# A graph and convolution layer on one core: the two score matmuls of a chunk on separate row groups of the array

## What was changed

The operands of the scores are laid out anew. `score_l` holds its rows twice, at partitions 0 to 15 and 32 to 47; `score_r` is half as wide, with the first 512 nodes at partitions 0 to 15 and the last 512 at 32 to 47. The first matmul of a chunk takes partitions 0 to 31 of both, the second partitions 32 to 63. `s_aug` becomes `s_left`, of which the second copy is written by one more VectorE copy, and `s_right`; they are turned by four transposes of 128 columns and four of 64, and copied to the operands by three ScalarE copies of 64 partitions by 512. In chunk 0 of every batch but the first, 18 convolution passes instead of 12 come ahead of the last message sum of the batch before.

```diff
--- before.py
+++ after.py
@@ -122,11 +122,12 @@
         n_hi = sb("n_hi", [P, N], F32R)
         n_lo = sb("n_lo", [P, N], F32R)
         score_l = sb("score_l", [P, N], F32R)
-        score_r = sb("score_r", [P, N], F32R)
+        score_r = sb("score_r", [P, BANK], F32R)
         s_f = sb("s_f", [P, NC, SOFF])
         s_sq = sb("s_sq", [P, NC, SOFF])
         s_norm = sb("s_norm", [P, NC, 1])
-        s_aug = sb("s_aug", [P, NC // 2, 2, 2, QUAD])
+        s_left = sb("s_left", [P, NC // 2, 2, 2, QUAD])
+        s_right = sb("s_right", [P, NC // 2, 2, QUAD])
         gates = sb("gates", [P, 3 * N])
         g_r = gates[:, 0:N]
         g_z = gates[:, N:2 * N]
@@ -390,11 +391,12 @@
 
             def scores(b, c):
                 if c == 0:
-                    pe.wait_ge(operands_set, 4 * (b + 1))
+                    pe.wait_ge(operands_set, 3 * (b + 1))
                 else:
                     pe.wait_ge(exp_done, b * NC + c)
-                for o, r in zip(banks(ps_s), banks(score_r)):
-                    mm = pe.matmul(o, score_l[:, c * P:(c + 1) * P], r, start=True, stop=True)
+                for h, o in enumerate(banks(ps_s)):
+                    rows = slice(h * QUAD, (h + 1) * QUAD)
+                    mm = pe.matmul(o, score_l[rows, c * P:(c + 1) * P], score_r[rows, :], start=True, stop=True)
                 mm.then_inc(scores_ready, 1)
 
             def sum_messages(b, p, c, first):
@@ -515,8 +517,11 @@
 
                 pe.wait_ge(aug_set, n + 1)
                 for c in range(NC // 2):
-                    mm = pe.transpose(ps_s[:, c * P:(c + 1) * P],
-                                      s_aug[:, c].rearrange("p h q k -> p (h q k)"), ident[:])
+                    pe.transpose(ps_s[:, c * P:(c + 1) * P],
+                                 s_left[:, c].rearrange("p h q k -> p (h q k)"), ident[:])
+                for c in range(NC // 2):
+                    mm = pe.transpose(ps_s[0:2 * QUAD, BANK + c * P:BANK + (c + 1) * P],
+                                      s_right[:, c].rearrange("p h k -> p (h k)"), ident[:])
                 mm.then_inc(aug_ready, 1)
 
             def gate_hn(g, p):
@@ -570,6 +575,8 @@
                         pe.wait_ge(ps_s_left, b + 2)
                     if c in (1, 2, 3, 5):
                         mid = n0 if c == 5 else n1
+                    if c == 0 and not first:
+                        mid = 18
                     if c == 4 and first:
                         mid = n0
                     if first or c not in EARLY:
@@ -766,10 +773,9 @@
             def both_operands(n):
                 act.wait_ge(aug_ready, n + 1)
                 for h in range(2):
-                    for q, operand in enumerate((score_l, score_r)):
-                        row = (2 * h + q) * QUAD
-                        act.copy(operand[0:KROWS, h * N // 2:(h + 1) * N // 2],
-                                 ps_s[row:row + KROWS, 0:N // 2]).then_inc(operands_set, 1)
+                    act.copy(score_l[0:2 * QUAD, h * BANK:(h + 1) * BANK],
+                             ps_s[2 * h * QUAD:2 * (h + 1) * QUAD, 0:BANK]).then_inc(operands_set, 1)
+                act.copy(score_r[0:2 * QUAD, :], ps_s[0:2 * QUAD, BANK:2 * BANK]).then_inc(operands_set, 1)
 
             def c_full(n):
 
@@ -987,7 +993,7 @@
 
 
                 def rows(a, z, right=False):
-                    return s_aug[:, :, :, int(right), a:z]
+                    return s_right[:, :, :, a:z] if right else s_left[:, :, :, 0, a:z]
 
                 def by_half(t):
                     return t.rearrange("p (h c) k -> p c h k", h=2)
@@ -1014,7 +1020,8 @@
                 done(dve.tensor_scalar(rows(6, 9, True), rows(3, 6), -2.0, None, ALU.mult), 9)
                 done(dve.tensor_scalar(rows(9, 12, True), rows(0, 3), -2.0, None, ALU.mult), 10)
                 dve.wait_ge(s_step, at_qlo)
-                dve.tensor_copy(rows(14, 16, True), rows(12, 14)).then_inc(aug_set, 1)
+                dve.tensor_copy(rows(14, 16, True), rows(12, 14))
+                dve.tensor_copy(s_left[:, :, :, 1, 0:KROWS], s_left[:, :, :, 0, 0:KROWS]).then_inc(aug_set, 1)
 
             def y_corners(n, p, k, first):
 
@@ -1335,10 +1342,11 @@
             dve.memset(h_f[:, :, PAD4 + T:], 0.0)
             dve.memset(e2_f[:, 2:4, W1:], 0.0)
             dve.memset(d_f[:, 3, W1:], 0.0).then_inc(pads_set, 1)
-            dve.memset(s_aug[:], 0.0).then_inc(se_zero, 1)
+            dve.memset(s_left[:], 0.0)
+            dve.memset(s_right[:], 0.0).then_inc(se_zero, 1)
             dve.wait_ge(se_zero, 1)
-            dve.memset(s_aug[:, :, :, 0, 14:16], 1.0)
-            dve.memset(s_aug[:, :, :, 1, 12:14], 1.0)
+            dve.memset(s_left[:, :, :, 0, 14:16], 1.0)
+            dve.memset(s_right[:, :, :, 12:14], 1.0)
             dve.memset(bse[:, 3:4], 0.0)
             dve.memset(w_node[:, P + 3:P + 4], 0.0).then_inc(se_zero, 1)
```

## The program it belongs to

```python
s = x @ w_se.T + b_se                       # three numbers for each node
sq = jnp.sum(s * s, axis=-1)
dist = sq[:, :, None] + sq[:, None, :] - 2.0 * jnp.einsum('bnd,bmd->bnm', s, s)
A = jnp.exp(-dist) * mask
msg = jax.nn.relu(x @ w_msg.T + b_msg)
x_nmp = jnp.einsum('bnm,bmd->bnd', A, msg)
# beside it: x_conv, a 1-wide and a 17-wide convolution along the nodes with batch norms
x_in = jnp.concatenate([x_conv, x_nmp], axis=-1)
# a GRU cell of x_in and x (gates r, z, n), then a layer norm of x + its output
```

## Baseline

| what | value |
|---|---|
| time, median of 3 | 402.7 us (402.36 to 402.9) |
| the profiled execution's own time | 402.59 us |
| its span in the trace | 400.8 us |
| TensorE matmuls (PE) busy | 390.0 us (97%), 2202 instructions |
| weight loads (PEld) busy | 327.2 us (82%) |
| VectorE (DVE) busy | 347.1 us (87%) |
| ScalarE (ACT) busy | 254.3 us (63%) |
| GpSimd (POOL) busy | 88.7 us (22%) |
| share of TensorE in the chain that ended last | 94% |
| of it the score matmuls, line 397 | 7% |
| granted TensorE clock, mean | 0.994 |

### Its profile

The page is one execution under the profiler, slowest core; times in us unless marked ns, Lnnn a source line. Parts: engine busy times, 40 slices in busy tenths (PEclk is TensorE's granted clock), DMA queues, the critical chain, the costliest instruction groups (busy, mean ns, idle before and its releaser), DMA issues.

```text
span 400.8 us, 6476 instructions
## 1 busy us (share of the span) xinstructions
PE 390.0 (97%) x2202; PEld 327.2 (82%) x2202; DVE 347.1 (87%) x593; ACT 254.3 (63%) x311; POOL 88.7 (22%) x68
## 2 busy tenths in 40 slices
PE   8999999999999999999999999999999999999991
PEld 8867778897889888898788987888888987889681
DVE  6999976899879998699968998789986999767875
ACT  2972696548855587448866479565874578653552
POOL 1000504007220244004240071201540033400102
PEclk9999999999999999999999999999999999999997
DMA  6743364113631337131552227311381125411011
GB/s 214 295 155 109 109 213 146 56 55 101 246 126 54 92 118 262 52 101 56 175 201 69 78 72 271 128 52 61 123 287 52 65 92 155 162 52 54 2 52 53
DMA packets 21824, 48.26 MB, mean 120 GB/s; under 512 B 2352, under 2 KB 11440, under 8 KB 21680
## 3 DMA queue, kind: packets, MB, share of 16 engines
q1 hardware_dynamic: 21808, 48.06, 35.4%
HBM read 43.85 MB, written 4.19 MB: 120 GB/s over the span
## 4 chain that ended last, share of the span: by engine, by line
PE 94%; ACT 2%; DVE 2%; issue 1%; POOL 0%; ACTq 0%; POOLq 0%; DVEq 0%
PE ps_c L443 28%; PE ps_m L385 25%; PE ps_n L413 14%; PE ps_n L417 9%; PE ps_s L397 7%; PE ps_m L511 3%; PE ps_n L622 2%; PE ps_m L559 2%; PE ps_s L518 1%; PE ps_s L385 1%; PE ps_s L511 1%; PE ps_n L385 1%; PE ps_c L385 1%; ACT a_f L698 1%; DVE stats L1107 0%
## 5 line engine op out<-in xcount | busy, mean ns | idle before, releaser
L698 ACT ACTIVATE a_f<-ps_s 128x1024 f32<-128x1024 f32 x64 | 65.7, 1026 | 68.4 <-PE ps_s L397 67.1
L443 PE MATMUL ps_c<-d_hi,w_hi 128*128 128x256 f32 x320 | 88.1, 283 | 0.2 <-ACT d_hi L727 0.2
L443 PE MATMUL ps_c<-d_hi,w_lo 128*128 128x256 f32 x320 | 88.2, 283 | 0.0
L443 PE MATMUL ps_c<-d_lo,w_hi 128*128 128x256 f32 x320 | 88.2, 283 | 0.0
L940 DVE TENSOR_TENSOR a_f<-a_f,adj_ring 128x1024 f32<-128x1024 f32 x64 | 78.9, 1233 | 8.0 <-ACT a_f L698 8.0
L443 PEld LDWEIGHTS ps_c<-d_hi,w_hi 128*128 128x128 f32 x320 | 59.2, 189 | 3.2 <-ACT d_hi L727 0.7
L443 PEld LDWEIGHTS ps_c<-d_lo,w_hi 128*128 128x128 f32 x320 | 59.5, 189 | 2.5
L443 PEld LDWEIGHTS ps_c<-d_hi,w_lo 128*128 128x128 f32 x320 | 59.4, 189 | 1.1
L193 POOL TENSOR_TENSOR d_lo<-d_f,d_hi 128x1040 fp32r<-128x1040 f32 x7 | 18.2, 2595 | 189.6 <-ACT d_hi L727 189.6
L945 DVE TENSOR_TENSOR a_lo<-a_f,a_hi 128x1024 fp32r<-128x1024 f32 x42 | 58.9, 1402 | 0.1
L707 ACT CAST a_hi<-a_f 128x1024 fp32r<-128x1024 f32 x42 | 44.0, 1047 | 12.4 <-PE ps_n L413 10.3
(11 more groups left out here) (227 smaller groups left out, 777.9 us busy)
## 6 DMA issues: line engine op xcount, KB each, us to landing
adj_ring<-adjT_in SPq DMA_DIRECT2D x64, 512.0 KB, 3.4
x_f<-xT_in SPq DMA_DIRECT2D x8, 512.0 KB, 4.0
x_gate<-xT_in SPq DMA_DIRECT2D x8, 512.0 KB, 4.7
out<-gates SPq DMA_DIRECT2D x32, 128.0 KB, 1.9
gates<-w_c_in SPq DMA_DIRECT2D x1, 1024.0 KB, 5.9
msg<-w_hh_in SPq DMA_DIRECT2D x1, 192.0 KB, 7.2
msg<-w_ih_in SPq DMA_DIRECT2D x1, 192.0 KB, 7.0
x_gate<-w_ih_in SPq DMA_DIRECT2D x1, 192.0 KB, 7.0
```

The source lines that it names most:

```text
L443: return pe.matmul(ps_c[:, at:at + T], w_at(w_lo if s == 2 else w_hi, k, t), (d_lo if s == 1 else d_hi)[:, d, t:t + T], start=begins, stop ...
L698: act.activation(a_f[c % ABUF][:], ps_s[:], ACT.Exp, scale=-1.0).then_inc(exp_done, 1)
```

## A guess before measuring

The prediction took TensorE to bound the kernel: -12.8 us for score pairs and +3.1 us for transposes gave -9.7 us, less 1.5 us given back for VectorE waits, so 402.7 us became 394.5 us, range 390.5 to 401.5 us.

## Timing with the edit

The kernel now needs 2.7% more time.

The changed kernel takes 413.22 us (413.01 to 413.35, 4 runs), the kernel before 402.77 us in the same comparison. The ratio is 1.0267, with a 95% interval of 1.0255 to 1.0279: 10.5 us slower. Its span in the trace is 411.5 us against 400.8 us.

The account below looks back on a forecast made before the run.

Parts of the forecast that it names:

- TensorE bounds the kernel where the change acts: In a middle stretch of 52 us, TensorE's matmuls are busy for all 52.00 us, so what leaves its queue shortens the span.
- the two matmuls run side by side: At each score pair, matmuls on different row groups run concurrently; the step most in doubt, shown by no run before.
- A pair takes little more than one, say 0.27 us. That is 0.20 us less for each of 64 pairs: At the score pairs on TensorE, 0.27 us in place of 0.47 us each, 12.8 us less in all.
- The eight transposes for each batch in place of four: At the turn between batches, four more transposes cost 0.39 us each batch, about 3.1 us over eight; 64-wide ones change little.
- the operand copies stay off the path: ScalarE drops one 0.58 us copy each batch, off the path; copies finish about when the scores want them.
- The allowance of 1.5 us for new waits: 1.5 us given back for new waits on VectorE, whose share of the shorter span rises.
- the six passes moved to cover an old one: Passes moved ahead of the gates cover the 0.81 us wait for normalised outputs, which would grow as TensorE arrives sooner.
- The strongest way to a slower kernel: Score matmuls still go one after the other, only transposes' cost remains, 405.8 us; slower by over 0.2% had chance 0.12.

## Review

### Why the prediction was wrong

The prediction was 394.5 us, with a range up to 401.5 us, and the kernel takes 413.22 us, against 402.77 us before. The main cause is that each time TensorE's queue goes from matmuls on all 128 rows of the array to ones on part of the rows and back, the two borders cost about 0.40 us, and running the two matmuls side by side gives back only 0.23 us. Of the 0.40 us some 0.22 us fit weight loads that are no longer done ahead; what holds the queue for the other 0.18 us is not shown. That is a loss of 9.8 us over 64 pairs by the starts of the matmuls. Four more transposes for each batch add 3.3 us, and 2.4 us come back elsewhere, 1.6 us of it where the gate matmuls start.

- **That TensorE bounds the kernel where the change acts: right.** TensorE is busy for 52.00 us of a middle stretch of 52 us before and after, at a granted clock of 1.00. VectorE falls from 45.71 to 43.94 us there. The whole loss could be read from the starts in TensorE's queue.
- **That the two matmuls run side by side: right.** Their starts are 3 ns apart in the median. The Trainium skill (TensorE: Matmul & The Clock Gate, Part 3: Packing small matmuls — row/col tiling) says that matmuls on distinct row groups run concurrently, with starts about 4 ns apart. On this the trace agrees. With the pair issued twice in the changed kernel, the added pair took only 231 ns, the time of one matmul.
- **"A pair takes little more than one, say 0.27 us. That is 0.20 us less for each of 64 pairs": this is the step that failed.** The sum priced the pair by the matmuls alone, and had no term for the loads of their weights or for the matmuls on either side. The pair itself, from its first start to the start behind it, fell from 466 to 430 ns, and its neighbours' steps grew by 95 and 106 ns. In the trace before, the loads of the scores start 0.22 us ahead of their matmul (158.45 to 158.67). In the trace after, they start with it (163.09 and 163.09), and so does the load of the 128-row matmul behind. From the matmul ahead to the second one behind, the medians sum to 929 ns before and 1094 ns after: 165 ns more, not 200 ns less.
- **Where the 165 ns come from.** With both score matmuls of the kernel before put on the same 32 rows, where they can't run side by side, the four steps are 327, 338, 322 and 342 ns against 232, 231, 235 and 231 ns before, 400 ns more. So a border costs some 90 ns until the first matmul starts (95 on the way in, 87 on the way out), and some 110 ns more until the next one does (107 and 111). These 110 ns fit the uncovered load: behind each border the second load record starts 107 ns after the first, and the record of the first matmul is about 0.50 us long where others have 0.39 us. That kernel took 424.65 us against 402.27 us. Side by side returns one matmul, 235 ns (400 less 165), and the borders stay.
- **That it is the border, and neither the small load nor the running side by side.** With the pair issued twice in the changed kernel, four matmuls sat between the same two borders and the time rose by 15.4 us, which is 64 x 0.24 us and no further border. With groups of 64 rows in place of 32 the kernel took 413.32 us, the same as the change. With all 128 rows and everything else of the change left in, it took 405.23 us.
- **The eight transposes for each batch in place of four: right.** Expected 3.1 us more, and their steps grew from 3.2 us to 6.5 us. That the new ones are 64 columns wide changed little (128 columns: 0.43 us for four, 64 columns: 0.44 us), and going from 128 to 64 columns of weights showed no border: the step across it is 109 ns, as between two of the same width.
- **That the operand copies stay off the path: right.** At the turn shown the three copies end at 195.12 and the scores start at 196.01.
- **The allowance of 1.5 us for new waits, and the six passes moved to cover an old one: the sum had the waits wrong, but the allowance was for a shorter span, which didn't come.** Before, the load queue waited at the gate weights for VectorE's normalised outputs, 4.7 us in all. After, this wait is gone, and by the starts of the matmuls there TensorE gets 1.6 us of it. A later arrival of TensorE is enough for that: with both score matmuls of the kernel before on the same 32 rows and no pass moved, the wait is gone too, and the time rose 2.2 us less than the pairs did (22.4 against 24.6 us). With the whole change but all 128 rows for the scores, so with the six passes moved and the pairs as short as before, it is gone as well. But there the load queue waits 1.2 us for ScalarE's gates, which it didn't before, and all steps outside the pairs and transposes together are only 0.2 us shorter. So where TensorE came no later, little was gained on balance; the six passes were not changed by themselves.
- **The strongest way to a slower kernel was told with the wrong mechanism.** It said that the matmuls would go one after the other and that the kernel would take 405.8 us. They went side by side, and the time was 7.4 us above that, because a cost outside the pair had no term.

### What to carry to other kernels

Before small matmuls are put on row groups, look at what stands on both sides of them. In this kernel one pair between 128-row matmuls loses, since the two borders cost 0.40 us and a pair saves 0.23 us. By these numbers at least two pairs in a row would be needed to gain (an estimate: 2 x 0.23 - 0.40 = 0.06 us a visit), so small matmuls are worth bringing together first. The kernel with each pair issued twice bears this out: its four scores and their neighbours took 1325 ns, where four 128-row scores one after another would take an estimated 929 + 2 x 233 = 1395 ns. And an operation is priced by the starts of its neighbours as well: here the pair itself got shorter, and the loss stands in the steps of matmuls that the change didn't touch.

### What the runs showed of the hardware that was not expected

- Going from 128-row matmuls to ones on 32 rows and back costs about 0.2 us each way (95 + 107 and 87 + 111 ns), and with 64 rows the starts are the same within 4 ns. Loads are not done ahead across it: at a pair between gate matmuls of the changed kernel the load queue shows 0.36 us of idle on the way in and 0.24 us on the way out, and the first load past each border starts together with its matmul (163.09 and 163.52).
- Between matmuls on the same small groups of rows, loads are done ahead again: with the pair issued twice all four loads are done 0.30 us after the first starts, and the second pair starts 0.33 us after the first. Two loads for different groups run side by side: 128 loads of 181 ns fill 11.8 us. On the same 32 rows 128 loads of 183 ns fill 18.7 us.
- A load under a running matmul of the same rows is what the kernel before does all the time (158.45 to 158.67, all of it 128 rows). The Trainium skill (TensorE: Matmul & The Clock Gate, Part 3: Packing small matmuls — row/col tiling) says that loads overlap running matmuls only when the row group differs. Here this sentence and the measurement differ, and the measurement decides: loads for the same rows were covered, and loads across a change in the number of rows were not.
- What holds the queue for the 90 ns ahead of the first matmul past a border is not shown by any of these runs. They give only its length (95 and 87 ns).
